# Expert output bias added by TensorE instead of VectorE, and image tokens multiplied over their own rows

## The diff under test

In the expert stage each down block gets one more matmul, of a matrix of ones by the expert's bias row (high part in row 0, low part in row 32, the rest zero), as the MLP stage has it. The broadcast loads of the bias and their semaphore go, and so does ScalarE's product `row_high_out`: VectorE makes both products. The bias rows of all five networks are loaded and split at once. In the attention stage MI holds the image tokens of both images of a pair in one matrix, copied by one instruction over all partitions, and the matmuls on it take 37 rows instead of 128.

```diff
-    MI = sb(one, "MI", [P, 2, D])
+    MI = sb(one, "MI", [P, D])
...
-    rb2 = sb(one, "rb2", [1, D])
+    rb2 = sb(one, "rb2", [1, NF, D])
...
-    b2r = sb(two, "b2r", [P, D], F32R)
-    b2t = sb(two, "b2t", [P, 4, D])
+    b2r = sb(two, "b2r", [P, NF, D], F32R)
...
-        vec(rb2[0:1, :], a["mlp_b2"].rearrange("(o d) -> o d", o=1))
+        vec(rb2[0:1, 0, :], a["mlp_b2"].rearrange("(o d) -> o d", o=1))
+        vec(rb2[0:1, 1:NF, :], a["exp_b2"].rearrange("(o e) d -> o e d", o=1))
...
-        def load_b2(i):
-            e = sp.value_load(plan[0:1, 0, i:i + 1], min_val=0, max_val=NE - 1)
-            sp.dma_start(b2t[0:TB, i % 4, :], a["exp_b2"][bass.ds(e, 1), :].rearrange("o d -> (o d)").partition_broadcast(TB)).then_inc(b2_in[i % 4], 16)
...
             load_w1(i, i % 2)
-            if i >= 4:
-                sp.wait_ge(y_ready, (i - 3) * TG)
-            load_b2(i)
...
-            for b in range(2):
-                own = slice(64 * b, 64 * b + NIMG)
-                last = copy(MI[own, b, 0:S], PS[own, 7, 0:S])
-            last.then_inc(lin_m_ready, 1)
+            copy(MI[:, 0:S], PS[:, 7, 0:S]).then_inc(lin_m_ready, 1)
...
-            if i >= 0:
-                row_high_out(i)
-
-        def row_high_out(i):
-
-            at, q = i % 2, i // 2
-            act.wait_ge(meta_ready, i + 1)
-            if q > 0:
-                act.wait_ge(added[at], 16 * TG * q)
-            for t in range(TG):
-                act.wait_ge(down_ps, (GROUPS + i) * TG + t + 1)
-                nc.scalar.activation(YO[:, at, t, :], PS[0:TB, 4 + t, 0:D], ACT.Copy, scale=cs[:, i, t:t + 1]).then_inc(high_out, 1)
...
-        steps.link(nc.vector.memset(b2r[:, :].bitcast(F32), 0.0))
+        steps.link(nc.vector.memset(b2r[:, :, :].bitcast(F32), 0.0))
         dve.wait_ge(vec_in, NVEC * 16)
-        steps.link(cp(b2r[0:1, :], rb2[:, :]))
-        tt(b2r[32:33, :], rb2[:, :], b2r[0:1, :].bitcast(F32), ALU.subtract)
+        steps.link(cp(b2r[0:1, :, :], rb2[:, :, :]))
+        tt(b2r[32:33, :, :], rb2[:, :, :], b2r[0:1, :, :].bitcast(F32), ALU.subtract)
...
             dve.wait_ge(meta_ready, i + 1)
-            dve.wait_ge(b2_in[i % 4], 16 * (i // 4) + 16)
+            if q > 0:
+                dve.wait_ge(added[at], 16 * TG * q)
             for t in ts_of:
-                dve.wait_ge(high_out, i * TG + t + 1)
+                dve.wait_ge(down_ps, (GROUPS + i) * TG + t + 1)
                 w = cs[:, i, t:t + 1]
+                steps.link(ts(YO[:, at, t, :], PS[0:TB, 4 + t, 0:D], w, None, ALU.mult))
                 stt(YO[:, at, t, :], PS[0:TB, 4 + t, D:2 * D], w, YO[:, at, t, :], ALU.mult, ALU.add).then_inc(down_read, 1)
                 dve.wait_ge(down_read, (GROUPS + i + 1) * TG + t + 1)
-                steps.link(stt(YO[:, at, t, :], b2t[0:TB, i % 4, :], w, YO[:, at, t, :], ALU.mult, ALU.add))
                 cp(flag[:, t:t + 1], ident[0:TB, 0:1]).then_inc(y_ready, 1)
...
             mm(o, MT[:, b, q], VL[:, b, :], True, False)
-            mm(o, MI[:, b, q], VL[:, 2, :], False, True)
+            mm(o, MI[64 * b:64 * b + NIMG, q], VL[64 * b:64 * b + NIMG, 2, :], False, True)
...
                 for c in range(2):
-                    last = mm(image_out[c], MI[:, c, q], VL[:, 2, :], False, True)
+                    own = slice(64 * c, 64 * c + NIMG)
+                    last = mm(image_out[c], MI[own, q], VL[own, 2, :], False, True)
...
-                    last = mm(bank[:, 0:D], gl[:, k, TB * t:TB * t + TB], w(k, D), False, bias is None and k == KH - 1)
+                    mm(bank[:, 0:D], gl[:, k, TB * t:TB * t + TB], w(k, D), False, False)
...
-                if bias is not None:
-                    last = mm(bank[:, 0:D], ones[:, :], bias, False, True)
-                last.then_inc(down_ps, 1)
+                mm(bank[:, 0:D], ones[:, :], bias, False, True).then_inc(down_ps, 1)
...
+                b2 = b2r[:, bass.ds(e + 1, 1), :].rearrange("p o c -> p (o c)")
...
-                    down(GROUPS + i, GH[at], GL[at], w2, None, (0, 1))
+                    down(GROUPS + i, GH[at], GL[at], w2, b2, (0, 1))
...
-                down(GROUPS + i, GH[at], GL[at], w2, None, (3,))
+                down(GROUPS + i, GH[at], GL[at], w2, b2, (3,))
```

More of the change, by code:

```diff
@@ L152, in build_program @@
     MT = sb(one, "MT", [P, 2, D])
-    MI = sb(one, "MI", [P, 2, D])
-    sb(one, "spare", [P, 2 * DA + 2 + 4 * DA + 11 * D - 4 * S - 6 * D - 4 * (NIMG + S)])
+    MI = sb(one, "MI", [P, D])
+    sb(one, "spare", [P, 2 * DA + 2 + 4 * DA + 12 * D - 4 * S - 6 * D - 4 * (NIMG + S)])
     U = sb(one, "U", [P, 3, D])
@@ L393, in build_program @@
     meta_ready = sem("meta_ready")
-    b2_in = [sem(f"b2_in{b}") for b in range(4)]
-    high_out = sem("high_out")
     y_ready = sem("y_ready")
@@ L430, in build_program @@
     block = ctx.enter_context(nc.Block())
-    NVEC = 13
+    NVEC = 14
     def bc(ap, n):
@@ L614, in _ @@
         nc.gpsimd.memset(MT[:, :, S:D], 0.0)
-        nc.gpsimd.memset(MI[:, :, :], 0.0)
+        nc.gpsimd.memset(MI[:, S:D], 0.0)
         nc.gpsimd.memset(PX[:, :, :, S:NTXT + 64], 0.0).then_inc(pool_step, 1)
@@ L980, in turn @@
                 row_high(i + 2)
-            if i >= 0:
-                row_high_out(i)
-        def row_high_out(i):
-            at, q = i % 2, i // 2
-            act.wait_ge(meta_ready, i + 1)
-            if q > 0:
-                act.wait_ge(added[at], 16 * TG * q)
-            for t in range(TG):
-                act.wait_ge(down_ps, (GROUPS + i) * TG + t + 1)
-                nc.scalar.activation(YO[:, at, t, :], PS[0:TB, 4 + t, 0:D], ACT.Copy, scale=cs[:, i, t:t + 1]).then_inc(high_out, 1)
         for i in range(-1, TILES - 1):
             turn(i)
-        row_high_out(TILES - 1)
     @block.vector
@@ L1940, in step @@
                 pe.wait_ge(prefix_read_done, n - 2)
-            down(n, GH[0], GL[0], mlp_w2, b2r[:, :], (0, 1))
+            down(n, GH[0], GL[0], mlp_w2, b2r[:, 0, :], (0, 1))
             if later:
                 gated_T(n - 1)
-            down(n, GH[0], GL[0], mlp_w2, b2r[:, :], (2,))
+            down(n, GH[0], GL[0], mlp_w2, b2r[:, 0, :], (2,))
             if n > 1:
@@ L1949, in step @@
                     gate(n - 1, n, t)
-            down(n, GH[0], GL[0], mlp_w2, b2r[:, :], (3,), n - 2 if n > 1 else None)
+            down(n, GH[0], GL[0], mlp_w2, b2r[:, 0, :], (3,), n - 2 if n > 1 else None)
         tokens_in(0)
@@ L1981, in turn @@
                     pe.wait_ge(prefix_read_done, GROUPS - 2)
-                    down(GROUPS, GH[at], GL[at], w2, None, (0,), None, last)
+                    down(GROUPS, GH[at], GL[at], w2, b2, (0,), None, last)
                     rows_T(2)
-                    down(GROUPS, GH[at], GL[at], w2, None, (1,))
+                    down(GROUPS, GH[at], GL[at], w2, b2, (1,))
                 else:
-                    down(GROUPS + i, GH[at], GL[at], w2, None, (0, 1))
+                    down(GROUPS + i, GH[at], GL[at], w2, b2, (0, 1))
                 if i == 1:
                     pe.wait_ge(ldiff_ready, GROUPS)
-                down(GROUPS + i, GH[at], GL[at], w2, None, (2,), last - 1 + i if i < 2 else None)
+                down(GROUPS + i, GH[at], GL[at], w2, b2, (2,), last - 1 + i if i < 2 else None)
                 if i == 2:
                     pe.wait_ge(prefix_read_done, GROUPS)
-                down(GROUPS + i, GH[at], GL[at], w2, None, (3,))
+                down(GROUPS + i, GH[at], GL[at], w2, b2, (3,))
         for i in range(-1, TILES):
```

## What the kernel has to compute

```python
scores = jnp.einsum('bsd,btd->bst', q, k) * scale
return jnp.einsum('bst,btd->bsd', scores, v)          # linear attention
...
x = x + ctx @ out_w.T + out_b                         # after 12-head softmax attention
x = x + jax.nn.gelu(x @ mlp_w1 + mlp_b1, approximate=False) @ mlp_w2 + mlp_b2
xm = _ln(x, ln2_g, ln2_b)
logits = xm @ gate_w.T + gate_b
topv, topi = jax.lax.top_k(logits, TOPK)              # 2 of 4 experts
gates = jax.nn.softmax(topv, axis=-1)
...
for e in range(NEXP):
    he = jax.nn.gelu(xm @ exp_w1[e] + exp_b1[e], approximate=False)
    oe = he @ exp_w2[e] + exp_b2[e]
    moe_out = moe_out + comb[..., e:e + 1] * oe
return x + moe_out
```

## The kernel as it stood

| | us |
|---|---|
| median of 3 runs | 1338.0 |
| lowest and highest | 1334.15, 1339.3 |
| profiled execution: its time | 1334.15 |
| profiled execution: its span | 1332.4 |
| busy: TensorE matmuls | 1213.9 (91%) |
| busy: VectorE | 979.5 (74%) |
| busy: ScalarE | 711.6 (53%) |
| busy: GpSimd | 421.0 (32%) |
| chain that ended last | TensorE 61%, VectorE 18%, issue 11%, GpSimd 5%, ScalarE 3% |

### One profiled run, no edit

The page is one execution under the profiler, slowest core; times in us unless marked ns, Lnnn a source line. Parts: engine busy times, 40 slices in busy tenths (PEclk is TensorE's granted clock), DMA queues, the critical chain, the costliest instruction groups (busy, mean ns, idle before and its releaser), DMA issues.

```text
span 1332.4 us, 28310 instructions
## 1 busy us (share of the span) xinstructions
PE 1213.9 (91%) x9838; PEld 1034.1 (78%) x9838; DVE 979.5 (74%) x2685; ACT 711.6 (53%) x1636; POOL 421.0 (32%) x395
## 2 busy tenths in 40 slices
PE   5699899998989899998987899999899999999995
PEld 4577777777767777777765699998788998998995
DVE  3477777778777787777765578777778788788784
ACT  1256555555556555564556655554545655655652
POOL 2011111111011110111010027877756545544545
PEclk8799999999999999999997999999999999999998
DMA  2390221102220121102400433336467676676753
GB/s 95 96 233 13 59 62 54 42 28 62 62 54 19 50 62 54 54 15 62 100 9 9 183 59 76 81 83 184 110 178 176 162 190 160 169 183 160 176 115 33
DMA packets 96970, 125.62 MB, mean 94 GB/s; under 512 B 9526, under 2 KB 89175, under 8 KB 92927
## 3 DMA queue, kind: packets, MB, share of 16 engines
q1 hardware_dynamic: 72463, 103.05, 26.0%
q0 software_dynamic: 24432, 21.62, 10.6%
HBM read 71.25 MB, written 53.38 MB: 94 GB/s over the span
## 4 chain that ended last, share of the span: by engine, by line
PE 61%; DVE 18%; issue 11%; POOL 5%; ACT 3%; DMA 1%; POOLq 0%; DVEq 0%; SPq 0%; ACTq 0%
PE PS L1533 52%; PE PS L1536 9%; POOL rs L634 2%; DVE st L1052 2%; POOL expert_rows L700 2%; DVE XA L1063 1%; DVE nb L1128 1%; DVE mv L1055 1%; DVE Z L1063 1%; DVE H L1095 1%; ACT XAT L754 1%; DVE PT L1133 1%; DVE ZS L1110 1%; DVE H L1092 1%; DVE ZL L1109 1%
## 5 line engine op out<-in xcount | busy, mean ns | idle before, releaser
L1533 PE MATMUL PS<-w2r,GH 128*120 (+1 forms) x864 | 258.0, 362 | 1.7 <-DVE GL L1303 1.2
L634 POOL TENSOR_TENSOR rs<-ve,minus_half 128x3 f32<-128x3 f32 (+1 forms) x80 | 58.8, 736 | 603.4 <-DVE ve L1057 603.4
L738 POOL DMA_INDIRECT out<-YO,ids x100 | 171.8, 1718 | 163.1 <-DVE flag L1486 89.0
L1533 PE MATMUL PS<-w2r,GL 128*120 (+1 forms) x864 | 217.2, 251 | 0.0
L944 ACT ACTIVATE GF<-PS,b1c 128x480 f32<-128x480 f32 x216 | 142.5, 660 | 129.2 <-PE PS L1533 120.0
L779 ACT ACTIVATE PX<-PS,nb 128x165 f32<-128x165 f32 x576 | 176.9, 413 | 61.8 <-DVE nb L1128 57.7
L1533 PE MATMUL PS<-XH,w1r 128*128 128x480 f32 x432 | 170.6, 395 | 10.8 <-ACT GF L944 6.3
L1533 PEld LDWEIGHTS PS<-w2r,GH 128*120 128x120 f32 x864 | 157.2, 182 | 4.8 <-DVE GL L1303 4.1
L1533 PEld LDWEIGHTS PS<-w2r,GL 128*120 128x120 f32 x864 | 159.4, 185 | 0.0
L1536 PE MATMUL PS<-ident,PX 128*128 128x128 f32 x864 | 136.7, 286 | 20.1 <-DVE PT L1133 13.4
L1128 DVE TENSOR_REDUCE nb<-PS 128x6 f32<-128x990 f32 x96 | 113.5, 1183 | 52.4 <-PE PS L1533 50.7
(11 more groups left out here) (250 smaller groups left out, 2352.5 us busy)
## 6 DMA issues: line engine op xcount, KB each, us to landing
w1r<-expert_w_parts SPq DMA_DIRECT2D x25, 1536.0 KB, 7.7
expert_rows<-empty SPq DMA_DIRECT2D x45, 369.4 KB, 5.8
RT<-expert_rows SPq DMA_DIRECT2D x25, 369.4 KB, 3.9
X<-x_scratch SPq DMA_DIRECT2D x11, 360.0 KB, 4.0
out<-X POOLq DMA_DIRECT2D x11, 360.0 KB, 5.6
XP<-in_patches SPq DMA_DIRECT2D x32, 108.0 KB
H<-in_txt SPq DMA_DIRECT2D x16, 192.0 KB, 3.8
out<-H SPq DMA_DIRECT2D x16, 192.0 KB
```

The lines of the kernel that those rows point to most:

```text
L634: nc.gpsimd.tensor_tensor(rs[:, k - 1, 0:n], ve[:, k - 1, 0:n], eps_half[:, 0:n], ALU.pow).then_inc(rstd_ready[k - 1], 1)
L738: nc.gpsimd.indirect_dma_start(out[:, :], bass.IndirectOffsetOnAxis(ap=ids[:, i, t:t + 1], axis=0), YO[:, i % 2, t, :], None, bounds_check ...
L1533: return nc.tensor.matmul(o, l, r, start=start, stop=stop)
```

## Forecast, written ahead of the run

The prediction took TensorE to bound the expert stage, so work added there is paid in full. It summed 9.5 - 2.5 - 0.5 + 0.3 = +6.8 us on 1338.0 to about 1344.5 us, range 1337 to 1349.

## Measured

New time over old: 1.0112, so slower.

| | before | after |
|---|---|---|
| median | 1337.62 us (4 runs) | 1353.07 us (4 runs) |
| lowest and highest | 1334.15, 1339.3 | 1346.15, 1355.45 |
| ratio of the times, 95% interval | | 1.0112, 1.0083 to 1.0142 |
| profiled execution: its time | 1334.15 | 1363.74 |
| busy: TensorE | 1213.9 us | 1246.6 us |

The change costs 15.4 us, 1.1%. A trace is therefore read here by its periods, which repeat, and not by its sum.

A forecast was written before the change was run, and what follows sets the result against it.

The forecast's parts named there:

- the expert part of the change: Expert stage and its setup: bias matmuls +9.5 us, setup +0.3, end -0.5, booked together as +9.3 us.
- the bias matmuls: Expert stage, TensorE: 100 added matmuls at 0.10 us each give +10 us, some hidden at the first tiles, so +9.5.
- the setup: Fivefold b2r setup on VectorE: perhaps 2.5 us once, mostly in idle time, booked as +0.3 us.
- the end: End of the kernel: ScalarE's 0.43 us leaves the chain, with its handover -0.5 us.
- the attention part: Attention stage: one MI copy for two, matmuls with fewer rows but the same columns; booked as -2.5 us.
- fewer rows save nothing: Attention stage, MI matmuls: they keep their columns, so restricting their rows changes nothing; no time booked.
- One copy for two: Attention stage: copies of 0.62 us together become about half; at most 3.3 us of weight-load waits returns, taken as -2.5.
- work moved between ScalarE and VectorE: Expert stage: VectorE idles beside the TensorE chain, so moving work between these two engines is nearly free.
- the prediction's strongest case for one: Attention stage: earlier MI copy moves each pair's chain up some 0.7 us over 16 pairs, near 1336; faster 0.08.

## Review

### Why the prediction was wrong

The changed kernel took 1353.07 us against 1337.62; the prediction said 1344.5, with 1349 as its upper bound. It had booked +9.3 us for the expert part of the change (the bias matmuls, both products on VectorE, the setup, the end) and -2.5 for the attention part (one MI with one copy, its matmuls over 37 rows). Run alone, the first cost 5.1 us (2.0 to 8.2) and the second 8.6 (5.9 to 11.2). So two errors stand against each other: with the expert part sized right and the attention part as it was booked, the forecast would have been further off.

**The main cause of what was measured.** Two things cost the 15.4 us. The expected one is the 100 added bias matmuls of the expert stage; with only the expert part of the change the kernel took 1344.54 us against 1337.99, ratio 1.0038. The one that was not expected, and at least as large, is the restriction of the MI matmuls to 37 rows: with only the attention part the kernel took 1345.76 us, ratio 1.0064, and with nothing but the row restriction 1347.48, ratio 1.0095. The two ratios of the parts multiply to 1.0102, within the interval of the whole, 1.0083 to 1.0142. Single runs at the same mean granted clock, 0.973, say the same: 1337.8 to 1339.0 us before, 1344.0 and 1345.1 with the expert part, 1352.6 and 1354.1 with the whole change.

**The step that failed: "fewer rows save nothing" was read as "fewer rows cost nothing".** The prediction looked at the columns of the MI matmuls, which do not change, put the restricted rows at nothing, and so booked -2.5 us for an attention part that cost 8.6. The rows decide something else: whether the weight load can run under the matmul before it. With products over 128 rows on both sides, the load of MI started 0.27 us after that of MT. With 37 rows it started 0.52 us after it, and the full-row transposes behind it lost 0.23 us of loader time as well. By the ends that the profile models, the load of MI began 0.32 us before the matmuls on MT ended with 128 rows (428.63 against 428.95), and 0.07 us before with 37 (435.32 against 435.39). The changed kernel's profile has this as 12.3 us of idle time in 48 pieces before loads of MI that nothing in it releases.

A kernel with 101 of 128 rows, in its one run, kept the overlap (42.62 us a pair, 42.60 before), one with 37 lost it (43.29). Before the transposes over all rows behind the 37-row product the loader idled as well, while the two loads of that product followed each other within 0.29 us. So it is not that fewer than 128 rows are used, but the change between a product over all rows and one over few. A pair of images crosses such a border four times where it did not before: into and out of the first MI product, into the second, and into the image tokens' MI products. The other borders of those MI products were there already, where TensorE goes from 128 to 64 columns, and already showed such idle time (in brackets) in the timeline of the kernel before:

```profile
429.21 0.20 PEld L1533 LDWEIGHTS PS<-VL,MT 128*64 128x64 f32 x4 [0.23 <-issue]
```

The price of rows could be seen there too: the loads of the Q and K products, over 64 rows, stand between transposes over 128 rows, and the loader of the kernel before idled 0.17 us before those loads (at 423.23 us) and 0.18 us before the transposes behind them (at 424.27), both times until "issue".

0.69 us over four borders is 0.17 us each, and over 15 pairs 10.4 us. The Trainium skill, page "TensorEngine Tiling (Array Packing)", section "Key Properties" under "Tiling Modes", says that changing the tiling mode, and not merely the tile, drains TensorE; the section "Available Configurations" lists 64 rows and 128 rows as different modes. The traces agree with that rule: 0.23 to 0.28 us of idle time at each of the four borders with 37 rows, and none there with 101. That it is a drain of TensorE is the page's account; the traces show the idle time and the lost overlap.

**The copy was sized about right.** One copy for two was to give back 2.5 us. The row restriction with two copies has a period of 43.29 us, with one copy 43.12: 0.18 us by 15 pairs is 2.7 us, and the waits of the weight loads for MI fell from 3.3 to 0.9 us. By the times of the two kernels alone, 1347.48 and 1345.76 us, it would be within the spread. By the periods it is a quarter of what the rows that came with it cost.

**The bias matmuls were sized right.** The prediction took the cost of one from the start of the next matmul in the MLP stage, 0.10 us. In the expert stage the period of a tile grew from 14.17 to 14.58 us, 0.10 us for each of four.

**The gain at the first tiles was missed.** The prediction took work moved between ScalarE and VectorE as free. In the steady part it was. At the first tiles of the expert stage the chain ran through ScalarE's product, which stood in that engine's order behind four scalings (1004.76 to 1007.43 us), and through the VectorE sums that waited for it. With both products on VectorE, the stretch up to the row transposes of the third tile was 45.8 us instead of 49.2 in spite of eight added matmuls. That the moved product made this gain is read from the two chains; no run moved the product without the rest of the expert part. At the end the prediction booked -0.5 us, and the trace of the expert part alone shows 15.2 to 13.4, or -1.8.

**What the setup cost is not shown.** The fivefold split of the bias rows takes VectorE 2.65 us instead of 0.82 (0.858, 0.649 and 1.147 for the three instructions), once, some 4 us into the MLP stage; the prediction booked +0.3. From the first transposes of that stage to its block of 42 matmuls it is 14.9 us with the expert part alone and 14.8 in the changed kernel, but 14.3, 14.3, 14.7 and 15.3 in the four kernels with the setup of before. So nothing of it can be told from the spread.

**The way to a faster kernel did not come.** In the prediction's strongest case for one, the merged copy would have moved a pair by some 0.7 us; it was worth 0.18 us.

**What a single trace would have told wrongly.** The profiled execution of the changed kernel took 1363.74 us, 10.7 above the median. One piece is larger than in the traces of the parts. The sum into H of the second pair came at 98.2 us, before at 89.3; TensorE's granted clock from 40 to 60 us was 0.50 there. With the attention part alone, which makes the same edits to this stage, that sum came at 93.0 us, with the expert part alone at 95.0, and with 101 rows, at 1338.41 us about as fast as the kernel before, at 93.3. The other is in none of them: in the third tile of the expert stage ScalarE and TensorE stood once (timeline, in brackets the idle time before):

```profile
1035.53 0.66 ACT L931 ACTIVATE GF<-PS,b1c 128x480 f32<-128x480 f32 x1 [11.44 <-remote]
```

```profile
1036.25 0.77 PE L1508 MATMUL PS<-XH,w1r 128*128 128x480 f32 x1 [5.54 <-ACT GF L931]
```

VectorE stood 3.86 us before its product at 1032.57 in the same way. The profile puts both down to "remote", a releaser that it cannot name, and in none of the other five traces does an engine wait for one. What held them stays open; since the parts add up to the median without it, it is not needed to explain the change.

### What to carry to other kernels

Restricting a matmul to the rows that hold data saves nothing when it still streams the same columns, and when its neighbours on TensorE use all 128 rows it cost here about 0.17 us at each border between the two, because the weight load hardly ran under the matmul before. Where the neighbours use all rows, leave such a product at 128 rows padded with zeros: a pair took 42.60 us so, and 43.29 with 37 rows. When a change has two independent halves, price each from its own stage: here one gain, the merged copy, was bound to a cost four times its size. No duration in the profile of the kernel before shows that cost, but idle time of the weight loader that ends in "issue" does, wherever that kernel already goes from one shape of product to another.

### What the runs showed of the hardware that was not expected

- A product over 101 rows behaves as one over 128: period 42.62 us against 42.60. A product over 37 rows between full ones leaves the weight loader idle for 0.23 to 0.28 us at each border, and the profile names no releaser for it, only "issue".
- A record's duration hides this. The median of the MI matmul rose from 326 to 373 ns, 47 ns, while the distance from the load of MT to that of MI rose from 0.27 to 0.52 us.
- Much of the spread of one kernel on this core goes with TensorE's mean granted clock over the span: runs with the attention part alone took 1342.96 us at 0.978 and 1348.85 us at 0.971. The clock does not tell all: with the expert part alone three runs at 0.977 took 1339.4 to 1340.0 us and two at 0.983 took 1346.6 and 1348.4, and why is not shown.
- In each trace the clock is at its lower level (a granted 0.50, 1.2 GHz) for a part of the first 60 us: from 40 to 50 us it was 1.00 in the kernel before and 0.50 in the changed one. Differences of 5 us between the sums of single traces of these kernels say little.
